# Feed forward of a hybrid transformer layer: two rounding activations placed at two successive positions, the running maximum one position later, the second product two positions further behind

**Trace summary.** One profiled execution on the slowest core, in us unless ns is written; L12 is line 12 of the kernel. 1 busy time (PEld: TensorE's weight loads), 2 busy tenths in 40 slices (PEclk: granted clock), 3 DMA queues, 4 the chain that ended last, 5 costly groups with the idle time before them and its releaser, 6 DMA issues.

```text
span 2648.6 us, 55012 instructions; the slowest of 8 cores (2628.0 to 2648.6 us)
## 1 busy us (share of the span) xinstructions
PE 2231.4 (84%) x17540; PEld 1274.2 (48%) x17540; DVE 1610.4 (61%) x3387; ACT 1866.2 (70%) x2471; POOL 627.2 (24%) x552
## 2 busy tenths in 40 slices
PE   4888888785688888996789999999987688888997
PEld 1434434343455555552345555555543455555563
DVE  2467787634877777772325444454434778877772
ACT  2567788742687777883259999999951677777885
POOL 2232222100033323333232222221100033332432
PEclk9989988887899999998899999999989889999999
DMA  7566676555001111002511000000317101111000
GB/s 213 156 215 200 211 223 206 177 185 195 33 9 49 49 49 41 33 33 80 167 63 43 18 18 18 18 2 2 97 58 265 53 16 49 49 49 41 33 33 32
DMA packets 103866, 230.26 MB, mean 87 GB/s; under 512 B 8226, under 2 KB 57508, under 8 KB 102564
## 3 DMA queue, kind: packets, MB, share of 16 engines
q1 hardware_dynamic: 103588, 226.75, 25.7%
HBM read 184.78 MB, written 41.94 MB: 86 GB/s over the span
## 4 chain that ended last, share of the span: by engine, by line
PE 48%; DVEq 14%; DVE 12%; ACT 9%; issue 8%; DMA 5%; POOL 2%; SPq 1%; ACTq 1%; POOLq 0%
PE f_y L1264 9%; PE f_h L1248 7%; PE s L669 7%; ACT PR L823 5%; DVEq L1423 5%; PE o0b L691 4%; PE m0b L629 4%; PE s L617 3%; PE s L758 3%; PE o1b L691 3%; DVEq L1413 3%; DVE T L1411 3%; PE m0a L629 2%; PE o2b L691 2%; ACT T L1314 2%
## 5 line engine op out<-in xcount | busy, mean ns | idle before, releaser
L823 ACT ACTIVATE PR<-s,LC 128x1024 bf16<-128x1024 f32 (+1 forms) x832 | 839.8, 1067 | 160.9 <-PE s L669 125.0
L1248 PE MATMUL f_h<-XQT,W1T 128*128 128x258 bf16 x4096 | 576.9, 289 | 145.0 <-DVE U L1414 130.7
L1248 PEld LDWEIGHTS f_h<-XQT,W1T 128*128 128x128 fp8e4 x4096 | 413.5, 103 | 325.1 <-issue 187.1
L1264 PE MATMUL f_y<-W2T,HQ 128*128 128x512 fp8e4 x2048 | 534.0, 390 | 22.4 <-ACT HQ L1347 15.1
L1380 POOL TENSOR_TENSOR HS<-HS,SB 128x1024 f32<-128x1024 f32 x128 | 326.4, 2579 | 319.1 <-ACT SB L1359 318.8
L1314 ACT ACTIVATE T<-f_h,CONVB,CONVP 128x256 f32<-128x256 f32 x512 | 284.2, 555 | 133.7 <-PE f_h L1248 129.4
L669 PE MATMUL s<-QT,KT 64*128 64x512 bf16 (+3 forms) x1664 | 325.1, 385 | 47.4 <-ACT PR L823 44.1
L1411 DVE SCALAR_TENSOR_TENSOR T<-f_h,CONVP,T 128x256 f32<-128x256 f32 x512 | 245.7, 480 | 187.4 <-ACT T L1314 161.8
L1264 PEld LDWEIGHTS f_y<-W2T,HQ 128*128 128x128 bf16 x2048 | 200.0, 100 | 209.7 <-issue 57.1
L1414 DVE SCALAR_TENSOR_TENSOR U<-f_h,CONVP,T 128x256 f32<-128x256 f32 x512 | 247.6, 484 | 40.7 <-issue 3.0
L1323 ACT ACTIVATE HS<-U 128x256 f32<-128x256 f32 x512 | 207.9, 406 | 49.5 <-DVE U L1414 49.5
(11 more groups left out here) (161 smaller groups left out, 2712.4 us busy)
## 6 DMA issues: line engine op xcount, KB each, us to landing
WU<-w SPq DMA_DIRECT2D x64, 512.0 KB, 5.1
AXIN<-w SPq DMA_DIRECT2D x44, 512.0 KB, 5.0
AXIN<-x SPq DMA_DIRECT2D x24, 512.0 KB, 6.0
WST<-wqkv SPq DMA_DIRECT2D x24, 512.0 KB, 7.8
AXIN<-xb SPq DMA_DIRECT2D x24, 512.0 KB, 5.2
W1T<-w1q SPq DMA_DIRECT2D x8, 1024.0 KB, 13.3
XIN<-xa SPq DMA_DIRECT2D x16, 512.0 KB, 5.8
W2T<-w2q SPq DMA_DIRECT2D x8, 1024.0 KB, 10.1
```

The lines of the kernel that those rows point to most:

```text
L823: s.activation(free_ap(PR, (n % PRING) * 1024 + r * 128, w), free_ap(SC[n % 2], r * 128, w), AF.Exp, scale=0.125, bias=LC[:, 28 + c % 2:29 ...
L1248: mm = t.matmul(g["f_h%d" % (n % 3)][:, 0:XW], W1T[:, d * DH + ch * 128:d * DH + (ch + 1) * 128], XQT[:, x0 + d * XW:x0 + (d + 1) * XW], s ...
L1264: mm = t.matmul(g["f_y%d" % (2 * k + half)][:], HQ[:, (m % QRING) * TCH + k * 128:(m % QRING) * TCH + (k + 1) * 128], W2T[:, ch * D + half ...
```

**Old kernel.**

| | before |
|---|---|
| time, median of 3 runs | 2669.91 us (2659.55 to 2797.26) |
| profiled execution: its own time / span of the core shown | 2650.11 us / 2648.6 us |
| spans of the 8 cores | 2628.0 to 2648.6 us |
| busy over the whole span: TensorE, ScalarE, VectorE, GpSimd | 84%, 70%, 61%, 24% |
| second feed forward, 2280 to 2380 us: TensorE, ScalarE, VectorE, GpSimd busy | 86.06, 79.83, 79.18, 37.23 us of 100 |
| granted TensorE clock in that stretch | 0.95 of full speed |
| one activation that rounds: into HS / into HQ | 1139 ns / 1149 ns |
| one activation for T0 / one SiLU / one absolute value of a group | 555 ns / 406 ns / 1057 ns |

**Task.**

```python
def act_quant(x):
    scale = 127.0 / jnp.clip(jnp.max(jnp.abs(x), axis=-1, keepdims=True), 1e-05)
    return jnp.clip(jnp.round(x * scale), -128, 127) / scale

def weight_quant(w):
    scale = 1.0 / jnp.clip(jnp.mean(jnp.abs(w)), 1e-05)
    return jnp.clip(jnp.round(w * scale), -1, 1) / scale

def bit_linear(x, w):                      # act_quant(x) @ weight_quant(w).T
    ...

h = bit_linear(x, w1)                      # 1024 -> 4096
h = depthwise_conv1d(h.transpose(0, 2, 1), conv_w, conv_b)   # 3 taps along the tokens
h = silu(h.transpose(0, 2, 1))
y = bit_linear(h, w2)                      # 4096 -> 1024

x = x + ffn(layernorm(x))
```

**Modification.** ScalarE's second rounding activation (`HQ`), which stood right behind the first (`HS`) at the positions with p % 4 = 3, now stands one position later, at p % 4 = 0, behind the first tap and the SiLU of that position. VectorE's running maximum of a group moves from p % 4 = 3 to p % 4 = 0. The second product, its evacuation on VectorE and its store move two positions back, from 45 behind the first product to 47; the loops of a feed forward are two positions longer. No instruction is added or taken away.

```diff
-POS = NS + HC + LAG
+YLAG = LAG + 2
+POS = NS + HC + YLAG
...
 # ffn_sp (store), ffn_pe (second product), ffn_dve (evacuation)
-        m = p - HC - LAG
+        m = p - HC - YLAG
...
 # ffn_act
             s.wait_ge(S["hm"], G + 1)
-            h0, q0 = (4 * G % RING) * TCH, (4 * G % QRING) * TCH
+            h0 = (4 * G % RING) * TCH
             s.activation(HS[:, h0:h0 + 1024], HS[:, h0:h0 + 1024], AF.Identity,
                          bias=g["MAG"][:, 0:1]).then_inc(S["hround"], 1)
+        G = (p - HC - LAG + 1) // 4
+        if p >= HC + LAG - 1 and (p - HC - LAG + 1) % 4 == 0 and G < NS // 4:
+
+            h0, q0 = (4 * G % RING) * TCH, (4 * G % QRING) * TCH
             if G >= 4:
 
                 done = G - 3
...
 # ffn_dve
-        if p % 4 == 3 and p > 3 and (p - 7) // 4 < NS // 4:
-            G = (p - 7) // 4
+        if p % 4 == 0 and p > 4 and (p - 8) // 4 < NS // 4:
+            G = (p - 8) // 4
             v.wait_ge(S["habs"], G + 1)
```

**Estimate beforehand.** TensorE was taken to set the pace where the two products overlap. Savings per chunk of 2 us on the convolution, 0.3 on HQ and half a microsecond of clock, over 13 chunks, gave 36 us: from 2665 to 2630 us, range 2588 to 2672.

**After the run.** The kernel now needs 0.68% more time.

| | before | changed |
|---|---|---|
| median of all runs of this comparison | 2719.91 us (2659.55 to 2797.26, 4 runs) | 2694.62 us (2676.25 to 2821.24, 4 runs) |
| undisturbed runs, ratio to before | 1 | 1.0068, 95% interval 1.0046 to 1.0089 |
| profiled execution: its own time / span | 2650.11 / 2648.6 us | 2676.25 / 2674.7 us |

Half of the runs of each kernel fell into a disturbed state, in which some cores show a lower TensorE clock, so the medians mislead and the ratio of the undisturbed runs (2676.25 and 2676.50 us for the changed kernel) is the one to read. The change made the kernel 0.68% slower, about 18 us, where 1.3% faster was forecast.

A forecast was written before the change was run, and what follows sets the result against it.

The forecast's parts named there:

- the maximum comes later, so it waits less for GpSimd, and the next convolution is already done: VectorE's running maximum in the overlap: less waiting and no second TensorE stop, within 2 us a chunk saved on the convolution.
- The first reason given for it: VectorE's later maximum starts deeper inside GpSimd's first instruction and waits less; no size of its own.
- The rival with the right mechanism: Single AB buffer: absolute value waits up to 1.9 us more at some three collided maxima a chunk; about 2700 us; slower chance 0.07.
- The two added positions only exchange work, about 1 us a feed forward; HQ's slack is worth 0.3 us a chunk: Second product moved back: overlapped work becomes work outside, about 1 us a feed forward; HQ's extra position saves 0.3 a chunk.
- Parting the two roundings lets three PSUM buffers hide them: ScalarE's 2.3 us rounding block, split, delays two taps by about 1.1 us each, which three PSUM buffers can hide.
- The wait for the chunk's maximum stays: TensorE's 10.7 us wait in the overlap stays, since the maximum moves back as far as it shortens.
- The term that was put at half a microsecond a chunk: TensorE's clock in the overlap: half a microsecond a chunk gained.
- The 37.1 us of standstill that the forecast started from: TensorE idle within 380 us of overlap: 24.6 on VectorE's convolution, 10.7 on the chunk's maximum, 1.8 on HQ.

**Why the prediction was wrong.**

**The main cause.** The buffer AB, one for all groups, lies between ScalarE's absolute value and VectorE's maximum. The change put the maximum of a group one position before the next group's absolute value, where it had been two before, so ScalarE had to stand until VectorE was through. Of the 126 groups in the program that follow another one, 123 waited, 185.7 us in all, against 24 groups and 24.7 us before. With a second such buffer, and the whole change otherwise as it was, these waits vanished and the kernel took 0.985 of the time of before, where the change as made took 1.007; with one buffer and the maximum alone put back to its old place it took 0.9935.

**The step that failed: "the maximum comes later, so it waits less for GpSimd, and the next convolution is already done", booked as a gain, with nothing in the sum for the wait at the buffer.** Moved alone, the later maximum made the kernel 3.5% slower. With the buffer doubled the same move made it faster by 0.84% of the time of before (0.9933 to 0.9849). So a gain was there, and the buffer turned it over. The first reason given for it saved VectorE nothing: with the change VectorE's maxima took 189.7 us of the program instead of 191.4, while the rounding of the next chunk's input, which now comes ahead of the maximum, grew from 25.9 to 34.7 us. With two buffers the later maximum took 12.2 us off the maxima and put 14.9 us on that rounding. Whether it is worth anything that the convolution goes first, no run isolates.

**The rival with the right mechanism was named, and mis-sized.** The forecast had the single buffer as its way to a slower kernel, at 2700 us, but counted only some three maxima a chunk, those that collide with GpSimd, at up to 1.9 us each: some 74 us over 13 chunks, half of which was to reach TensorE. The trace has 161 us of new waits, at nearly every group, while TensorE's waits in all grew by some 25 us. Nearly a third of the waits are about 0.3 us long: in the one looked at the maximum takes its plain 1.22 us and ScalarE has only a first tap and a SiLU to do meanwhile. The longest take 4.2 us. One of 4.15 us comes not at a collided maximum but where VectorE was late with the next chunk's input, whose rounding had itself met GpSimd (1.82 us, against 0.75 alone). A count of what each engine has between the two ends of the buffer, 1.22 us against about 0.9, would have pointed to it before any run.

**Why 161 us of new waiting cost only 18 us.** ScalarE had slack: before, it stood 129.4 us for the first product and 49.5 us for the convolution, and after the change 70.2 and 4.6 us, so 104 us of the new waits took the place of old ones. The rest can make ScalarE late with first taps. On TensorE the wait on the convolution grew from 130.7 to 165.6 us and that on the chunk's maximum from 24.7 to 32.5 us, while its idle time before the second product fell from 22.4 to 5.0 us: together some 25 us more, on the slowest core of each kernel, beside 26 us between their spans in these two executions.

**"The two added positions only exchange work, about 1 us a feed forward; HQ's slack is worth 0.3 us a chunk": mis-sized.** Done alone, the second product two positions further behind made the kernel 0.46% faster, about 12 us, three times the 4 us that were booked for HQ (there HQ gains two positions; in the change, where it is itself made one position later, one). TensorE's idle time before the second product fell by 10.9 us there, but its waits on the convolution and on the chunk's maximum grew by 18.3 us, so the trace doesn't show the gain as shorter waits.

**"Parting the two roundings lets three PSUM buffers hide them": not seen by itself, large beside the late maximum.** On top of the slack alone the parting moved the ratio from 0.9954 to 0.9935, and the intervals overlap. With the maximum late and one buffer it was worth 1.7% (1.0238 to 1.0068). That a ScalarE which is held up elsewhere pays for a 2.3 us block, and one with time to spare can hide it, fits the waits, but no run isolates it.

**"The wait for the chunk's maximum stays": near.** It grew from 24.7 to 32.5 us.

**The sum.** The forecast of 2630 us was 0.987 of the 2665 us it started from. The kernel that has the whole change and a second buffer measured 0.985, but that the two agree is luck. The forecast took some 30 us from TensorE's waits and 6.5 us from the clock. In the profiled executions, over the two feed forwards from the first matmul to the last, as the mean of the eight cores, the kernel with the second buffer was 35 us shorter than before (1170.1 against 1205.3 us): TensorE's idle time fell by 8.4 us, and its busy time by 26.7 us, at a granted clock of about 0.955 of full speed against 0.93. The term that was put at half a microsecond a chunk was most of the gain. In the change as made the idle time grew by 21.3 us and the clock stayed at 0.93. No run shows why the clock was granted so. The 37.1 us of standstill that the forecast started from also left out two waits of the same stretch, 2.8 us on the evacuation of the second product and 2.7 us on the spreading of the scale.

**What to carry to other kernels.**

Before moving one end of a handover, add up what each engine does between the producer's next write and the consumer's last read: a single buffer works as a barrier between the two engines, and moving its consumer one step closer to the next write can make it close at nearly every pass. A change of several parts should be priced with each part alone and against the buffers that it leans on; here the same move of the maximum was worth +3.5% or -0.84% of the time, by one 4 KB buffer per partition. A time that comes out as forecast doesn't show that its terms were right: split it into waiting and busy time, and read the granted clock beside it. When ScalarE or VectorE waits more and TensorE hardly does, look at whose slack, the time it had to spare, was used up; the next change may find it gone.

**What the runs showed of the hardware.**

GpSimd's multiplication holds up not only VectorE's maximum (1.22 us alone, up to 3.3 us beside it). The input's rounding in place, one SBUF tensor in and one out in f32, was caught once on core 7 before (2.60 us), and ten times (1.80 to 1.87 us) when the new order put it into GpSimd's burst, a run of multiplications back to back, while a reduction of the same tile was not. In the changed kernel, second feed forward of core 7 (least, median and longest in ns):

```profile
L133 DVE TENSOR_REDUCE FSC<-XN x12: 1207/1209/1214, 2099.3 to 2496.3; 128x1 f32<-128x1024 f32 x12
L147 DVE TENSOR_SCALAR XN<-XN,FSC x12: 745/754/1855, 2102.2 to 2501.0; 128x1024 f32<-128x1024 f32 x12
```

Over the program the rounding took 25.9 us before, 34.7 us with the change and 40.8 us with the second buffer, so collisions moved to it from the maximum, and with the change more came (8.8 us) than went from the maxima (1.7 us). The reduction at 2315.74 us, inside a burst that ran from 2309.56 to 2319.86 us, took 1.21 us as always.

The Trainium skill, on the page "SBUF — State Buffer", section "Who interferes with whom", says that VectorE and GpSimd share a port pair, as an exclusive lock; that an operation with two SBUF inputs contends for it with a GpSimd instruction that reads SBUF; that `tensor_scalar` can contend as well, and that `tensor_reduce` on this chip never does. The trace agrees in all three: 1.22 to 3.3 us, 0.75 to 1.86 us, and 1.207 to 1.214 us.
